# Context products in spread half ticks of the first chunks, and four routed units of each late chunk weighed by ScalarE and added by GpSimd

**Profile.** The page is one execution under the profiler, slowest core; times in us unless marked ns, Lnnn a source line. Parts: engine busy times, 40 slices in busy tenths (PEclk is TensorE's granted clock), DMA queues, the critical chain, the costliest instruction groups (busy, mean ns, idle before and its releaser), DMA issues.

```text
span 1303.6 us, 23736 instructions
## 1 busy us (share of the span) xinstructions
PE 1113.0 (85%) x7464; PEld 960.2 (74%) x7464; DVE 1010.9 (78%) x2393; ACT 586.5 (45%) x1506; POOL 637.0 (49%) x377
## 2 busy tenths in 40 slices
PE   5145544899969998799889999999999999999998
PEld 3133333789858988688788888889888888888887
DVE  2999999989999899898537444445688888888887
ACT  2212222465636555355454645454344444444443
POOL 4889997898788987899340110101011111111200
PEclk9999985799989999799899999999999999999999
DMA  6101112889748886589666255552000000000000
GB/s 226 49 25 41 40 41 73 264 269 284 224 151 263 278 253 208 187 240 294 189 198 206 78 176 160 174 162 79 22 25 25 25 25 25 26 25 25 26 9 17
DMA packets 125035, 166.41 MB, mean 128 GB/s; under 512 B 10032, under 2 KB 67568, under 8 KB 124912
## 3 DMA queue, kind: packets, MB, share of 16 engines
q1 hardware_dynamic: 119792, 152.31, 38.1%
q0 software_dynamic: 5120, 12.59, 2.9%
HBM read 137.60 MB, written 27.26 MB: 126 GB/s over the span
## 4 chain that ended last, share of the span: by engine, by line
PE 56%; DVE 25%; issue 8%; POOL 7%; ACT 2%; DMA 1%; SPq 0%; DVEq 0%; POOLq 0%; ACTq 0%
PE ZB L1276 8%; DVE q_sb L898 6%; PE YB L1290 6%; PE YD L1328 5%; DVE s L873 4%; PE ZD L1244 4%; PE ZD L1246 4%; PE ZD L1245 4%; POOL prod L586 3%; PE YB L1328 3%; PE ZB L1244 2%; DVE own_prod L862 2%; PE ZB L1246 2%; PE ZB L1245 2%; POOL xs L596 2%
## 5 line engine op out<-in xcount | busy, mean ns | idle before, releaser
L562 POOL TENSOR_TENSOR rstd<-ve,neghalf 128x4 f32<-128x4 f32 x64 | 65.6, 1025 | 516.6 <-DVE ve L827 515.2
L683 ACT ACTIVATE hid<-ZB,w2b 128x128 f32<-128x128 f32 x768 | 215.8, 378 | 159.0 <-PE YB L1290 78.5
L574 POOL TENSOR_TENSOR prod<-q_sb,kv_sb 128x2048 f32<-128x2048 f32 x48 | 216.3, 4507 | 51.9 <-DVE q_sb L898 31.6
L586 POOL TENSOR_TENSOR prod<-s,kv_sb 128x2048 f32<-128x2048 f32 x48 | 215.2, 4505 | 10.6 <-DVE q_sb L898 10.5
L1276 PE MATMUL ZB<-bt,w1b 128*128 128x128 f32 x1536 | 213.2, 284 | 4.9 <-ACT hid L683 4.7
L1276 PEld LDWEIGHTS ZB<-bt,w1b 128*128 128x128 f32 x1536 | 197.0, 200 | 8.5 <-issue 8.0
L1290 PE MATMUL YB<-w2b,hid 128*128 128x128 f32 x1024 | 141.4, 282 | 0.0
L1290 PEld LDWEIGHTS YB<-w2b,hid 128*128 128x128 f32 x1024 | 129.1, 194 | 14.2 <-ACT hid L683 8.0
L705 ACT ACTIVATE own_prod<-ZD 128x512 f32<-128x512 f32 x102 | 61.1, 599 | 154.6 <-PE ZD L1246 152.3
L1095 DVE TENSOR_TENSOR prod<-own_prod,ZD 128x512 f32<-128x512 f32 x102 | 69.5, 682 | 75.0 <-ACT own_prod L705 51.7
L1110 DVE SCALAR_TENSOR_TENSOR own_prod<-YD,gate,own_prod 128x128 f32<-128x128 f32 x320 | 89.7, 342 | 46.5 <-PE YD L1328 44.6
(11 more groups left out here) (249 smaller groups left out, 2321.0 us busy)
## 6 DMA issues: line engine op xcount, KB each, us to landing
w2b<-in_w SPq DMA_DIRECT2D x96, 516.0 KB
w1b<-in_w SPq DMA_DIRECT2D x96, 512.0 KB
xb<-xs SPq DMA_DIRECT2D x96, 128.0 KB
ctx_t<-in_ctx SPq DMA_DIRECT2D x32, 256.0 KB
x2d<-x2s SPq DMA_DIRECT2D x48, 128.0 KB
x<-in_x SPq DMA_DIRECT2D x16, 256.0 KB
xs<-zrow SPq DMA_DIRECT2D x4, 1024.0 KB, 10.5
xrow<-in_x SPq DMA_DIRECT2D x16, 256.0 KB, 3.6
```

Source lines behind the costliest of these rows:

```text
L574: pool.tensor_tensor(out=prod[:, t % 2, :].rearrange("p (h e d) -> p h e d", h=HEADS, e=HEADS), in0=q.unsqueeze(2).broadcast_to([P, HEADS, ...
L586: pool.tensor_tensor(out=prod[:, (t + 1) % 2, :].rearrange("p (h d e) -> p h d e", h=HEADS, e=HEADS), in0=s0[:, t, :, :].unsqueeze(2).broa ...
L683: act.activation(hid[n % 2][:, j, k * RT:(k + 1) * RT], ZB[j // 2][:, at:at + RT], ACT.Relu, bias=w2b[t % 3][:, k, e, FJ * D + j:FJ * D + ...
```

**Old kernel.**

| | before |
|---|---|
| time, median of 3 runs | 1307.96 us |
| time of the profiled execution | 1305.32 us |
| its span in the profile | 1303.6 us |
| TensorE busy (share of the span) | 1113.0 us (85%) |
| VectorE busy | 1010.9 us (78%) |
| ScalarE busy | 586.5 us (45%) |
| GpSimd busy | 637.0 us (49%) |
| mean granted clock of TensorE | 0.959 |

**Task.**

```python
x = x + tanh(g_xattn[0]) * xattn0(layernorm(x), ctx)         # per token, 16 heads against 16 heads
x = x + tanh(g_ffn[0]) * ffn0(layernorm(x))                  # 8 experts, two of them per token, 128 -> 512 -> 128
x = x + tanh(g_xattn[1]) * xattn1(layernorm(x), ctx)
x = x + tanh(g_ffn[1]) * ffn1(layernorm(x))

def xattn1(vis, lang):
    vis_key, lang_key = vis @ W_vk.T + b_vk, lang @ W_lk.T + b_lk          # lang_key: of the context alone
    vis_value, lang_value = vis @ W_vv.T + b_vv, lang @ W_lv.T + b_lv      # lang_value: of the context alone
    attn = softmax(vis_key @ lang_key.T * 128 ** -0.5)
    return attn @ lang_value + attn @ (attn.T @ vis_value)

def ffn1(xt):
    scores = softmax(xt @ gate_w.T)
    weights, idx = top 2 of (scores + gate_bias), weighed by scores
    y = sum over 8 routed experts e of gate_e * ((silu(xt @ w1[e].T) * (xt @ w3[e].T)) @ w2[e].T)
    z = silu(xt @ sw1.T) * (xt @ sw3.T) @ sw2.T              # two shared experts
    return y + z
```

**Change tried.** The products of the context, `lk` and `lv`, are made for all 16 chunks in half ticks 31 to 91 (`LANG_AT`), while the first attention runs: TensorE makes both, with the bias of `lv` added by two products of one row, ScalarE copies them out, and they are stored to DRAM (`lk_d`, `lv_d`). The cross stage loads them back where it loaded the context; `val` has one product per tile instead of two, and VectorE adds the loaded `lv` where it added the bias row. The name `lk` leaves the turns of the two PSUM banks. From the first chunk whose second feed-forward lies behind the experts (`FIRST_ACT`), the outputs of units 2 to 5 are weighed by ScalarE (four activations of 128x128 with the gate as scale, into `y_act`) and added to `xd` by GpSimd, one half tick after the output product; VectorE's sums of units 6 to 9 come one half tick later than before.

```diff
--- before.py
+++ after.py
@@ -82,11 +82,27 @@
+LANG_AT = [16 * (c // 4) + 31 + (0, 2, 9, 12)[c % 4] for c in range(NC)]
+LANG = {half: c for c, half in enumerate(LANG_AT)}
 UNIT_IN = {1: 0, 2: 1, 4: 2, 5: 3, 7: 4, 8: 5, 10: 6, 11: 7, 13: 8, 14: 9}
-C_FIRST = {0: "lk", 1: "vk", 2: "vv", 4: "bdt"}
+FIRST_ACT = next(d for d in range(NC) if 2 * C0[d] + 16 > EXPERTS_END + 4)
+BY_ACT = (2, 3, 4, 5)
+WEIGHED = {(d, u): (d - FIRST_ACT) * len(BY_ACT) + i + 1 for d in range(FIRST_ACT, NC) for i, u in enumerate(BY_ACT)}
+STEP = {}
+for _d in range(NC):
+    for _u in range(1, UNITS):
+        if (_d, _u) not in WEIGHED:
+            STEP[_d, _u] = len(STEP) + 1
+C_FIRST = {1: "vk", 2: "vv", 4: "bdt"}
 C_LATER = {0: "xt2", 1: "sc", 4: "val", 5: "att", 7: "xt3"}
...
@@ -99,7 +115,7 @@
 def d_parts(tick):
-    return [(c, tick - C0[c] - 8) for c in range(NC) if 0 <= tick - C0[c] - 8 <= 8]
+    return [(c, tick - C0[c] - 8) for c in range(NC) if 0 <= tick - C0[c] - 8 <= 9]
...
@@ -293,16 +310,19 @@
         vv_sb = sb("vv_sb", [P, TILES, D])
-        u_sb = vv_sb
+        u_sb, lv_sb = vv_sb, ctx2_t
+        ctx_l = [ctx2_t[:], xn2[:, :, :].rearrange("p j d -> p (j d)")]
         sc_sb = sb("sc_sb", [P, TILES, SEQ])
         blockdiag, blockdiag_t = sb("blockdiag", [P, TILES, P]), sb("blockdiag_t", [P, TILES, P])
+        lang_k, lang_v = [lk_t[:], xt2[:]], [t[:, :, :].rearrange("p j d -> p (j d)") for t in (vv_sb, blockdiag_t)]
         x3 = own_prod[:, 0:CH].rearrange("p (j d) -> p j d", j=TILES)
         su = own_prod[:, CH:3 * CH].rearrange("p (i n) -> p i n", i=2)
+        y_act = [prod[:, 1, i * CH:(i + 1) * CH].rearrange("p (j d) -> p j d", j=TILES) for i in range(2)]
         hu = [prod[:, 0, i * CH:(i + 1) * CH] for i in range(1, 4)]
...
@@ -507,15 +530,31 @@
                         load_pair(t + XB)
+                for c in range(NC):
+                    if half == (LANG_AT[c - 2] + 1 if has(c - 2) else LANG_AT[c] - 4):
+                        if has(c - 2):
+                            sp.wait_ge(pe_lang.sem, pe_lang.at(c - 2))
+                        sp.dma_start(ctx_l[c % 2], ctx_in[:, c * CH:(c + 1) * CH]).then_inc(ld_cl[c % 2].sem, 16)
+                if half - 2 in LANG:
+                    c = LANG[half - 2]
+                    sp.wait_ge(lang_s.sem, lang_s.at(c))
+                    sp.dma_start(lk_d[c], lang_k[c % 2]).then_inc(st_lang[c % 2].sem, 16)
+                    sp.dma_start(lv_d[c], lang_v[c % 2]).then_inc(st_lang[c % 2].sem, 16)
                 if not later:
                             if has(c - 1):
-                                filled(sp, "val", c - 1)
-                            sp.dma_start(ctx2_t[:], ctx_in[:, c * CH:(c + 1) * CH]).then_inc(ld_cc.sem, 16)
+                                filled(sp, "sc", c - 1)
+                            else:
+                                for i, st in enumerate(st_lang):
+                                    sp.wait_ge(st.sem, st.at((NC - 2 + i) // 2))
+                            sp.dma_start(lk_t[:], lk_d[c]).then_inc(ld_lk.sem, 16)
+                            if has(c - 1):
+                                emptied(sp, "val", c - 1)
+                            sp.dma_start(lv_sb[:], lv_d[c]).then_inc(ld_lv.sem, 16)
                     for d in range(NC):
                         if tick == C0[d] + 17:
-                            sp.wait_ge(xd_s.sem, xd_s.at(d))
+                            sp.wait_ge(xd_s.sem, STEP[d, UNITS - 1])
                             sp.dma_start(out_v[d], xd[:]).then_inc(st_out.sem, 16)
...
@@ -607,6 +646,15 @@
                                             bass.IndirectOffsetOnAxis(ap=homes[:, c, j:j + 1], axis=0)).then_inc(ld_x2[j].sem, 16)
+            def add_unit(d, u):
+                n = WEIGHED[d, u]
+                if u == BY_ACT[0]:
+                    pool.wait_ge(xd_s.sem, STEP[d, 1])
+                else:
+                    pool.wait_ge(added.sem, n - 1)
+                pool.wait_ge(y_s.sem, n)
+                pool.tensor_tensor(out=xd[:], in0=xd[:], in1=y_act[n % 2][:], op=ALU.add).then_inc(added.sem, 1)
...
@@ -635,6 +683,10 @@
                             gather(c, (2, 3))
+                for d, kd in d_parts(tick):
+                    u = UNIT_OUT.get(2 * kd + later - 1)
+                    if (d, u) in WEIGHED:
+                        add_unit(d, u)
...
@@ -703,6 +755,17 @@
                 act.activation(su[:, u % 2, :], unit_pair[PAIR[d, u][0]][0][:], ACT.Silu).then_inc(silu_s.sem, 1)
+            def unit_weighed(d, u):
+                n = WEIGHED[d, u]
+                if n > 2:
+                    act.wait_ge(added.sem, n - 2)
+                act.wait_ge(route.sem, route.at(d))
+                act.wait_ge(pe_f.sem, pe_f.at(d, u))
+                b = unit_sums[SUM[d, u][0]]
+                for j in range(TILES):
+                    last = act.activation(y_act[n % 2][:, j, :], b[:, j * P:(j + 1) * P], ACT.Copy, scale=gate[:, j, u - SHARED:u - SHARED + 1])
+                last.then_inc(y_s.sem, 1)
...
@@ -737,6 +800,16 @@
                     exp_heads(a, 1)
+                if half - 1 in LANG:
+                    c = LANG[half - 1]
+                    if has(c - 2):
+                        act.wait_ge(st_lang[c % 2].sem, st_lang[c % 2].at(c // 2 - 1))
+                    elif c == 0:
+                        act.wait_ge(raw_lo.sem, raw_lo.at(PIECES - 1))
+                    act.wait_ge(pe_lang.sem, pe_lang.at(c, 1))
+                    act.activation(lang_k[c % 2], ZB[0][:], ACT.Identity, bias=bcol[:, CBLK:CBLK + 1]).then_inc(lang_s.sem, 1)
+                    act.wait_ge(pe_lang.sem, pe_lang.at(c))
+                    act.activation(lang_v[c % 2], ZB[1][:], ACT.Copy).then_inc(lang_s.sem, 1)
                 made = place(half, 1)
...
@@ -752,8 +825,6 @@
                     for c, kc in c_parts(tick):
-                        if kc == 0:
-                            with_bias(lk_t[:], "lk", c, CBLK)
                         if kc == 1:
...
@@ -1019,6 +1096,11 @@
+            def values(c):
+                b = filled(dve, "val", c)
+                dve.wait_ge(ld_lv.sem, ld_lv.at(c))
+                dve.tensor_tensor(out=u_sb[:], in0=tiles(b), in1=tiles(lv_sb), op=ALU.add).then_inc(free_of("val", c), 1)
             def score_max(c):
...
@@ -1061,6 +1143,8 @@
                 dve.wait_ge(lexp.sem, lexp.at(d))
+                if (d - 1, BY_ACT[-1]) in WEIGHED:
+                    dve.wait_ge(y_s.sem, WEIGHED[d - 1, BY_ACT[-1]])
                 dve.tensor_reduce(out=lsum[:], in_=lg[:], axis=X, op=ALU.add).then_inc(r, 1)
...
@@ -1104,7 +1188,9 @@
                 dve.wait_ge(pe_f.sem, pe_f.at(d, u))
-                dve.wait_ge(xd_s.sem, xd_s.at(d, u - 1))
+                if (d, u - 1) in WEIGHED:
+                    dve.wait_ge(added.sem, WEIGHED[d, u - 1])
+                dve.wait_ge(xd_s.sem, STEP[d, u] - 1)
                 b = unit_sums[SUM[d, u][0]]
...
@@ -1112,8 +1198,11 @@
             def unit_half(d, pos):
-                if pos in UNIT_OUT:
-                    unit_sum(d, UNIT_OUT[pos])
+                back = 1 if d >= FIRST_ACT else 0
+                if UNIT_OUT.get(pos) == 1:
+                    unit_sum(d, 1)
+                elif (d, UNIT_OUT.get(pos - back)) in STEP and UNIT_OUT[pos - back] > 1:
+                    unit_sum(d, UNIT_OUT[pos - back])
                 if pos in UNIT_IN:
...
@@ -1207,7 +1296,7 @@
                         if kc == 4:
-                            biased(BLV, u_sb, "val", c)
+                            values(c)
                         if kc == 5:
...
@@ -1270,6 +1359,8 @@
                     pe.wait_ge(relu_s.sem, relu_s.at(n - 1, SUB * (js[-1] + 1)))
+                else:
+                    pe.wait_ge(lang_s.sem, lang_s.at(NC - 1))
                 for j in js:
...
@@ -1313,7 +1404,10 @@
                 if earlier is not None:
-                    pe.wait_ge(xd_s.sem, earlier + 1)
+                    if earlier in WEIGHED:
+                        pe.wait_ge(y_s.sem, WEIGHED[earlier])
+                    else:
+                        pe.wait_ge(xd_s.sem, STEP[earlier])
                 elif i == 0:
...
@@ -1375,6 +1469,17 @@
+            def languages(c):
+                if has(c - 1):
+                    pe.wait_ge(lang_s.sem, lang_s.at(c - 1))
+                else:
+                    pe.wait_ge(raw_lo.sem, raw_lo.at(PIECES - 1))
+                pe.wait_ge(ld_cl[c % 2].sem, ld_cl[c % 2].at(c // 2))
+                pe.matmul(ZB[0][:], ws[:, WLK:WLK + P], ctx_l[c % 2], start=True, stop=True).then_inc(pe_lang.sem, 1)
+                bias_rows_of(ZB[1][:, :], BLV, D, TILES)
+                by_token(ZB[1], ctx_l[c % 2], WLV, D, start=False).then_inc(pe_lang.sem, 1)
             def cross(name, c):
...
@@ -1386,9 +1491,6 @@
                     last.then_inc(done, 1)
-                if name == "lk":
-                    pe.wait_ge(ld_cc.sem, ld_cc.at(c))
```

(32 more changed lines are left out.)

**Forecast.** TensorE was taken to bound the kernel from about 820 us to the end. 1308 - 33 (removed work) - 5 (`ut_lo` wait) + 5 (context products in the first chunks) = 1275 us, between 1263 and 1292 us.

**Effect.** Change in run time: -0.86%.

| | before | after |
|---|---|---|
| time, median | 1306.92 us (4 runs) | 1296.41 us (4 runs, 1291.83 to 1297.54) |
| ratio to before, 95% interval | | 0.9914 [0.9886, 0.9942] |
| time of the profiled execution | 1305.32 us | 1291.83 us |
| its span | 1303.6 us | 1289.8 us |

The kernel is faster by 10.5 us, 0.9%, where 33 us were forecast; 1296.4 us lies above the forecast range of 1263 to 1292 us. The before of this table is the three runs known ahead and one more. The profiled execution of after is the fastest of its four, 4.6 us under their median.

The account below looks back on a forecast made before the run.

Parts of the forecast that it names:

- TensorE sets the pace from 820 us to the end, so what leaves it there shortens the kernel, in all sixteen chunks.: From about 820 us to the end TensorE, busy 97.3 of 100 us behind the experts, was taken to set the pace.
- The removed work is 2.07 us a chunk, 33 us.: In the cross stages, `lk` (1.0 us) and the context part of `val` (1.06 us) leave TensorE: 33 us for sixteen chunks.
- The wait of the next chunk's transposes for VectorE's `ut_lo` (the remainder of the transposed tokens) goes, 5 us.: In the cross stages, with `lk` gone from the bank turns, this 7.2 us wait should mostly go: 5 us gained.
- The context products cost 5 us in the first chunks.: In the first chunks they fall into TensorE's holes; 5 us allowed for late TensorE or ScalarE work.
- The rival: In the first chunks, each context step holds up VectorE and GpSimd 3.4 us, 55 us in all, ending at 1325; slower: 0.04.
- The weighing pays nothing of itself.: Moving sums, 5.5 us a chunk, from VectorE to ScalarE gains nothing itself, since both stay under TensorE.

**Why the prediction was wrong.**

**The main cause.** The change gained 10.5 us and not 33, because over the last ten chunks most of what left TensorE was replaced by waiting. Behind the experts TensorE was 97.3% busy, but its loop over a chunk was closed by two waits for other engines, and the two removed pieces of work stood just in these. The 0.86 us of `lk` lay inside the 2.91 us between the transposes of `xn3` (the normalised input of the second feed-forward) and those of the next chunk's `xn` (the normalised input of its cross stage), which ScalarE's copy of the first transposes and its normalisation set; these are 2.91 us in every variant in which TensorE reads the normalised `xn`, with the product in or out. The 0.89 us of the context part of `val` hid the lateness of VectorE, whose queue held up the product needed next: with the context products moved alone TensorE waited 0.78 us there, in the full change 0.24 us. Moving the context products alone left a chunk at 32.29 us against 32.35 us and the time at 1304.1 us (0.9984 of before); the weighing alone left it at 32.35 us (1.0018). Only both together took 0.57 us from a chunk: the weighing frees VectorE, so that the removed part of `val` comes through.

Point by point:

- *TensorE sets the pace from 820 us to the end, so what leaves it there shortens the kernel, in all sixteen chunks.* This step failed. Where experts run beside the chunk it held from chunk 2 to chunk 5: 1.70 to 1.75 us came back of 1.75. Behind them 0.57 us did. For the ten chunks there that is 1.18 us each, 12 us, the largest piece of the miss. With a product of `lk`'s size put back into its place a chunk took the same 31.78 us; taking ScalarE's chain from TensorE's path, by transposing the unnormalised tokens, gave 0.69 us a chunk and 1289.9 us.
- *The removed work is 2.07 us a chunk, 33 us.* Too large. It was worked out from busy times, where consecutive products overlap: a product begins while the one ahead still counts as busy. By start times it is 0.86 + 0.89 = 1.75 us, 28 us. The Trainium skill, TensorE: Matmul & The Clock Gate, section "Step-by-step: what each phase is for", says that one product's drain overlaps the fill of the next; the trace agrees, with eight recorded instructions of 278 ns that follow each other in 0.89 us.
- *The wait of the next chunk's transposes for VectorE's `ut_lo` (the remainder of the transposed tokens) goes, 5 us.* The row went and the time did not. Beside it stood the wait for ScalarE's `xn`, which ended at almost the same moment: the distance stayed 2.91 us. A wait's row names what came last, and says nothing of what would come last without it.
- *The context products cost 5 us in the first chunks.* About right in size, though the profile after shows less. In it attention chunks 2 to 11 run mostly 1.6 us late, 3.2 us at most, and the fifteenth 0.8 us. In four variants that run the same program up to chunk 5 of the cross stage, the fifteenth is 2.6 to 7.4 us late, 4.3 us on average, each by one profile. The context products did fall into holes of TensorE, which went from 74 to 91 busy us of 130 there while VectorE stayed near its limit (125 and 123 us). The rival, that each of the sixteen context steps holds up VectorE and GpSimd, 55 us in all, did not happen.
- *The weighing pays nothing of itself.* True for it alone (1308.5 us against 1306.1 us; 0.6 us of the loss lies behind the last chunk's `ut_lo`), and misleading, since the context products pay behind the experts only with it: put products of the size of `val`'s context part back with the weighing in, and a chunk takes 32.33 us; without the weighing, taking the same part out gained nothing.

Against 1275 us the miss is 21.4 us: 12 us for the ten chunks, 5 us for the removed work that was priced too high, and 5 us for the wait for `ut_lo` come to 22 us. That these add up so well leans on the first chunks, where what the cross stages of chunks 0 to 2 gained and what the context products cost cannot be told apart.

The pieces of the profiled pair: +1.6 us in the first chunks, -10.8 us from there to chunk 5, -5.3 us over the ten chunks behind the experts, +0.7 us at the end, together -13.8 us. The middle piece isn't steady: the four variants with the same program up to there were at chunk 5 only 1.5, 2.9, 3.4 and 5.5 us ahead of the profile before, where the profile after was 9.2 us ahead. So part of its lead is luck. Set against the variant with the product of `lk`'s size put back (1298.0 us, close to the other executions of the changed kernel, 1295.7 to 1297.5 us), the profile after is 4.0 us ahead at chunk 0 and gains 2.3 us more between chunks 1 and 2; behind chunk 2 the two take the same time to 0.1 us. One pause of TensorE, at about 720 us, where it waits for ScalarE's `hid` (the inner layer of the first experts), was 1.6 us in the profile after and 2.3 to 2.4 us in the variants. That explains some 0.7 us of it; the rest stays open.

**What to carry to other kernels.**

A busy share of 97% doesn't prove that an engine sets the pace. Before pricing a product removed from it, look at the chain that ended last around that very place: if the chain leaves the engine and comes back behind the product, the product is free, and removing it gains nothing until the other engine's chain is shortened. Price what does lie on the chain by distances between start times, not by busy times. Where two engines close a loop in turn, a 2 by 2 of the halves of a change shows what neither half shows alone.

**What the runs showed of the hardware.**

A small operation of VectorE, from SBUF to SBUF, waited for GpSimd. The operation that makes `nmean` (128x4) took 170 ns before and 170 ns with the context products moved alone, but 928 ns on average with GpSimd's additions beside it. The group between 1000 and 1200 us, before and after:

```profile
L826 DVE TENSOR_SCALAR nmean<-mv 128x4 f32<-128x4 f32 x12 | 2.0, 170 | 0.4
```

```profile
L903 DVE TENSOR_SCALAR nmean<-mv 128x4 f32<-128x4 f32 x13 | 12.1, 928 | 0.5
```

First GpSimd's timeline after, then VectorE's:

```profile
1061.01 1.28 POOL L657 TENSOR_TENSOR own_prod<-own_prod,prod 128x512 f32<-128x512 f32 x1
...
1063.76 1.28 POOL L657 TENSOR_TENSOR own_prod<-own_prod,prod 128x512 f32<-128x512 f32 x1
```

```profile
1061.33 1.01 DVE L903 TENSOR_SCALAR nmean<-mv 128x4 f32<-128x4 f32 x1
1062.25 0.16 DVE L904 TENSOR_SCALAR ve<-mv 128x4 f32<-128x4 f32 x1
...
1064.22 0.84 DVE L903 TENSOR_SCALAR nmean<-mv 128x4 f32<-128x4 f32 x1
```

Both times it ends with GpSimd's addition (1062.34 and 1062.29; 1065.06 and 1065.04), while the mean of the sums that read PSUM is 337 ns against 341 ns before. Twice a chunk that is 1.5 us of VectorE. The Trainium skill, SBUF — State Buffer, section "Who interferes with whom", says that an operation of VectorE that uses both of its ports and GpSimd exclude each other for a whole instruction; the trace fits, with those two pairs of ends, though no run here shows that this operation uses both ports. It did not lengthen the 2.91 us, which is the same with the context products moved alone, where `nmean` takes 170 ns. What it costs elsewhere was not tried apart.

The granted clock of TensorE between 130 and 260 us was 0.78 of full speed before and 0.68 after, though TensorE was busy longer (91 us against 74): more of the stretch was at 1.2 GHz instead of 2.4 GHz. How much of the 17 us is new work and how much is the same work at the lower clock was not told apart. VectorE was busy 125 of the 130 us before and 123 after, GpSimd 115 and 114, so the first attention ran near their limit in both.
